# Last stage of a one-core token tower: VectorE's work of neighbouring groups interleaved, the first group's load and addition in halves

## The chip, the cores and the metric

The kernel runs on one core of a Trainium2 chip. The metric is device time in microseconds (us) for one execution. The kernel before was run three times: 390.37, 394.35 and 398.28 us, median 394.35 us. One further execution was recorded by the hardware profiler; every duration below comes from it.

## The reference

Input `x` has 128 sequences of 256 tokens with 128 features. The reference keeps the 16 best tokens of each block of 128, runs a gated retention block on them, then a mixture of experts with two of eight experts for each token, and ends with a layer norm:

```python
h = _L0_tok_ref(x, ...)                      # 4096 tokens are kept
h = h + _L0_attn_ref(_layernorm(h), ...)
h = h + _L0_ffn_ref(_layernorm(h), ...)

# the end of _L0_ffn_ref, x here is the normalised h
combined = jnp.einsum('bskd,bsk->bsd', sel, conf)      # two expert outputs, weighted
return layer_norm(x + combined, out_g, out_b)
```

The last stage of the kernel computes that last `layer_norm` and the last `h +`.

## The kernel before

The 4096 kept tokens are 32 tiles of 128 tokens, and four tiles make a group: `G = 8` groups of `GT = 4` tiles, and `GN = 512` columns. All is in float32. The kernel is written engine by engine, with semaphores set and awaited by hand; each engine executes its instructions in the order in which they stand.

The stages are: choosing tokens, gathering them, the retention block and router, the experts in 71 slots, and the last stage. Each slot ends with GpSimd (POOL) scattering the slot's 128 rows into the DRAM tensor `pairs`, two rows for each token, one per chosen expert (line 404). `x` of the norm is already folded into one of the two, so that the sum of a token's two rows is `x + combined`.

The last stage treats the eight groups like this:

- SP (SyncE) waits until all scatters have landed (line 358), then issues eight loads of 512 KB, one for each group, from `pairs` into `arena`, each with a semaphore `s_load[g]` of its own (line 360).
- TensorE (PE) waits for `s_load[g]` and adds the two rows of each token by two matrix products with the identity, into one of four PSUM banks `pacc[g % 4]`, which is a part of `pscore` (line 1257). The bank of group g is free once ScalarE has normalised group g - 4 (`s_norm4`).
- VectorE (DVE), in `spread_of(g)`, takes the statistics of the four tiles with `bn_stats` (line 646), combines them with `bn_aggr` (line 649), and writes minus the mean and the variance plus epsilon (lines 1005, 1006). Three drains stand in it: after `bn_stats`, after `bn_aggr`, and at the end, where the drain raises `s_stat3`. A drain keeps what follows on VectorE from starting before what precedes is finished.
- POOL raises the variance to the power -0.5 (line 374, `rstd`) and multiplies by minus the mean (line 416, `nm`).
- ScalarE (ACT) writes the normalised rows, four instructions for each group (line 559), into one of two buffers (which the program also calls `actT` and `xnT`); it may do so once the product of group g - 2 is done (`s_mul4`).
- VectorE, in `last_part(g)`, multiplies by the gain `outg` (line 1011) and adds the residual `hsel` (line 1016), into one of two output buffers (`gateT`).
- SP stores each group with one DMA of 256 KB (line 363).

VectorE's order is what the change is about: it takes the statistics of groups 0 and 1 first, and then does in a loop the whole of `spread_of(g + 2)` followed by the whole of `last_part(g)`:

```python
spread_of(0)
spread_of(1)
for g in range(G):
    if g + 2 < G:
        spread_of(g + 2)
    last_part(g)
```

Of the kernel before, what the change touches and what calls it, by code (L numbers as in the profile page):

```python
# [20 lines left out]
ALU = mybir.AluOpType  # L21
# [7 lines left out]
P = 128  # L29
B, S, D = 128, 256, 128  # L30
# [5 lines left out]
GT = 4  # L36
GN = GT * P
G = TILES // GT
# [3 lines left out]
EPS = 1e-5  # L42
# [60 lines left out]
def program(nc, x, tok_w, tok_b, wq, wk, wv, wg, wo, gn_w, gn_b, ffn_wg, w1, b1, w2, b2,  # L103
# [5 lines left out]
    pair_groups = pairs.rearrange("(g j p k) d -> g p j k d", j=GT, p=P, k=2)  # L109

    with ExitStack() as ctx:
        def sb(name, shape, dt=F32):
            return ctx.enter_context(nc.sbuf_tensor(name, shape, dt))
# [4 lines left out]
        def sem(name):  # L118
            return ctx.enter_context(nc.semaphore(name))
# [87 lines left out]
        halves = sb("halves", [P, 2 * GT])  # L207
        var4, rstd4 = sb("var4", [P, 4, GT]), sb("rstd4", [P, 4, GT])
        nm4, minus4 = sb("nm4", [P, 4, GT]), sb("minus4", [P, 4, GT])
        stats3, meanvar3 = sb("stats3", [P, GT, 6]), sb("meanvar3", [P, GT, 2])  # L210

        def by_token(m):
            return m[:, :].rearrange("p (t d) -> p t d", t=GT)
# [50 lines left out]
        s_load = [sem(f"s_load{g}") for g in range(G)]  # L264
        s_acc, s_stat3, s_rs4, s_nm4, s_norm4, s_mul4, s_fin = (sem(n) for n in (
            "s_acc", "s_stat3", "s_rs4", "s_nm4", "s_norm4", "s_mul4", "s_fin"))
        s_out = [sem("s_out0"), sem("s_out1")]
        s_wbig = sem("s_wbig")

# [36 lines left out]
        @block.sync  # L306
        def _(sp):
            def load_chunk(c, lo, hi, done):
                half, k = c // NCH, c % NCH
                if c >= RING:  # L310
                    sp.wait_ge(s_score, c - RING + 1)
                    sp.wait_ge(s_xturn, c - RING + 1)
                sp.dma_start(xring[:, c % RING, lo * D:hi * D],
                             x_chunks[half * P:(half + 1) * P, k, lo * D:hi * D]).then_inc(done, 16)

            load_chunk(0, 0, FIRST, s_first)
            sp.dma_start(tokw[:, :], tok_w[0].partition_broadcast(P)).then_inc(s_x0, 16)
            sp.dma_start(ident, consts[:, C_ID:C_ID + P]).then_inc(s_ident, 16)
            load_chunk(0, FIRST, CH, s_x[0])
            sp.dma_start(tokcol[:, :], tok_w[0].unsqueeze(1)).then_inc(s_ident, 16)  # L320
            for c in range(1, CHUNKS):
                load_chunk(c, 0, CH, s_x[c % RING])
                if c == NCH - 1:
                    sp.dma_start(cst[:, :], consts).then_inc(s_cst, 16)
                    for dst, src in small:
                        sp.dma_start(dst, src).then_inc(s_w, 16)
            sp.wait_ge(s_score, CHUNKS)
            sp.wait_ge(s_xturn, CHUNKS)
            for e in range(E):
                sp.wait_ge(s_norm, e // 2 + 1)  # L330
                sp.dma_start(w1_s[:, e, 0:HID], w1[e]).then_inc(s_wbig, 16)
                sp.dma_start(w2_s[:, e, :, :], w2[e].rearrange("(c p) d -> p c d", p=P)).then_inc(s_wbig, 16)
            sp.dma_start(b2_s[:, :, :], b2.partition_broadcast(P)).then_inc(s_wbig, 16)
            sp.dma_start(outg[:, :], out_g.partition_broadcast(P)).then_inc(s_wbig, 16)
            sp.dma_start(outb[:, :], out_b.partition_broadcast(P)).then_inc(s_wbig, 16)
            sp.wait_ge(s_zrow, 3)
            sp.dma_start(routed[E * REGION:E * REGION + P, :], zrow[:, :]).then_inc(s_ztile, 16)
            sp.wait_ge(s_cnt, 2)
            for e in range(E):
                end = sp.value_load(rowend[0:1, e:e + 1], min_val=0, max_val=E * REGION - P)  # L340
                sp.dma_start(routed[ds(end, P), :], zrow[:, :]).then_inc(s_pad, 16)
            sp.wait_ge(s_tabT, 1)
            for buf in range(ROWBUF):
                sp.wait_ge(s_scat[buf], 16 * 2 * GT * len(range(buf, G, ROWBUF)))
            sp.wait_ge(s_pad, 16 * E)
            sp.wait_ge(s_ztile, 16)

            def load_slot(i, u):
                s = i * XB + u
                row = sp.value_load(table[0:1, ds(s, 1)], min_val=0, max_val=E * REGION)  # L350
                if exists(s - XB, SLOTS):
                    sp.wait_ge(s_xt, s - XB + 1)
                    sp.wait_ge(s_y, s - XB + 1)
                sp.dma_start(xin[:, u, :], routed[ds(row, P), :]).then_inc(s_xin[u], 16)

            repeat(sp, load_slot, SLOTS, XB)
            for u in range(4):
                sp.wait_ge(s_pairs[u], 16 * len(range(u, SLOTS, 4)))
            for g in range(G):
                sp.dma_start(ypair[:, g, :, :, :], pair_groups[g]).then_inc(s_load[g], 16)  # L360
            for g in range(G):
                sp.wait_ge(s_fin, g + 1)
                sp.dma_start(out_groups[g], yo[:, g % 2, :, :]).then_inc(s_out[g % 2], 16)
            for odd in range(2):
                sp.wait_ge(s_out[odd], 16 * (G // 2))
# [198 lines left out]
        def _(dve):  # L564
# [434 lines left out]
                nc.vector.scalar_tensor_tensor(out=yslot[:, u, :], in0=down[s % 2][:, 0:D], scalar=xin[:, s % XB, AT_CONF:AT_CONF + 1],  # L999
                                               in1=biased[:, s % 2, :], op0=ALU.mult, op1=ALU.add).then_inc(s_y, 1)  # L1000

            def spread_of(g):
                dve.wait_ge(s_acc, g + 1)
                statistics(stats3, meanvar3, [pacc[g % 4][:, j * D:(j + 1) * D] for j in range(GT)])
                nc.vector.tensor_scalar(minus4[:, g % 4, :], meanvar3[:, :, 0], -1.0, None, ALU.mult)
                nc.vector.tensor_scalar(var4[:, g % 4, :], meanvar3[:, :, 1], EPS, None, ALU.add)
                dve.drain().then_inc(s_stat3, 1)

            def last_part(g):
                dve.wait_ge(s_norm4, g + 1)  # L1010
                nc.vector.tensor_tensor(yw[g % 2][:, :, :], y[g % 2][:, :, :], outg[:, :].unsqueeze(1).to_broadcast([P, GT, D]),  # L1011
                                        ALU.mult).then_inc(s_mul4, 1)
                dve.wait_ge(s_mul4, g + 1)
                if g >= 2:
                    dve.wait_ge(s_out[g % 2], 16 * (g // 2))
                nc.vector.tensor_tensor(yo[:, g % 2, :, :], yw[g % 2][:, :, :], hsel[:, g * GT:(g + 1) * GT, :],  # L1016
                                        ALU.add).then_inc(s_fin, 1)

            spread_of(0)
            spread_of(1)  # L1020
            for g in range(G):
                if g + 2 < G:
                    spread_of(g + 2)
                last_part(g)

        @block.tensor
        def _(pe):
# [221 lines left out]
                lower(s, expert)  # L1249
                expert = expert_next  # L1250

            for g in range(G):
                pe.wait_ge(s_load[g], 16)
                if g >= 4:
                    pe.wait_ge(s_norm4, g - 3)
                for k in range(2):
                    last = pe.matmul(pacc[g % 4][:, :], ident, ypair[:, g, :, k, :], start=(k == 0), stop=(k == 1))  # L1257
                last.then_inc(s_acc, 1)
# [21 lines left out]
```

## Time and profile before

| what | value |
|---|---|
| median of three runs | 394.35 us (390.37 to 398.28) |
| the profiled execution | 394.68 us |
| its span, first to last instruction | 392.9 us |
| mean granted TensorE clock | 0.867 of full speed |
| VectorE busy | 278.0 us, 71% |
| TensorE matrix products busy | 301.3 us, 77% |
| last stage, first load's issue to the end of the span | 354.89 to 392.9 us |

The span is the time between the first and the last instruction on the core; 1.8 us of the execution lie around it. The change concerns only the last stage, some 38 us. Rows of the timeline give the start of a group of instructions in us from the span's start, the time from the first start to the last end, the engine, the line, the operation with output and input, and how many; what stands in brackets is the idle time of the engine just before and what ended it. Shares of busy time over the whole span say nothing about this stage; it is read in its own window.

### The profile page before, as it was taken

To read this page: it belongs to the slowest core of one execution; us is meant where nothing else is said; L and a number is where in the kernel's file an instruction comes from. 1 tells how busy PE (TensorE), PEld (TensorE's weight loads), DVE (VectorE), ACT (ScalarE), POOL (GpSimd) and SP (SyncE) were. 2 spreads that over 40 slices of the span, in tenths; PEclk is the share of its full clock that TensorE was granted. 3 is DMA by queue.
4 is the path that set the end of the run, shared out by engine and by line. 5 is a ranking of instruction groups with operands and counts; after the bars stand their busy time and mean duration, and the time that the engine had idled before them with its cause. 6 is when DMAs were issued, how large, how long until landed. Compare 5 with 4: busy or idle time off the path is not lost.

```text
span 392.9 us, 11514 instructions
## 1 busy us (share of the span) xinstructions
PE 301.3 (77%) x3353; PEld 263.3 (67%) x3353; DVE 278.0 (71%) x1493; ACT 215.0 (55%) x573; POOL 184.1 (47%) x189
## 2 busy tenths in 40 slices
PE   0896979799898998353106999999999999974920
PEld 0896947567676777252006999999999999962300
DVE  2897799878999898877601666666666666640894
ACT  1221255667988785321004787777777777740452
POOL 3003750067147576667760455555555455550541
PEclk9999998878989897655555999999999999995985
DMA  6999910325435111111312222222222222107623
GB/s 217 425 388 422 403 47 4 88 63 164 124 91 169 37 53 51 41 42 63 97 48 55 59 69 70 69 68 64 70 73 67 63 77 69 51 17 253 201 81 107
DMA packets 35829, 45.38 MB, mean 116 GB/s; under 512 B 6029, under 2 KB 29745, under 8 KB 33856
## 3 DMA queue, kind: packets, MB, share of 16 engines
q1 hardware_dynamic: 30432, 34.11, 26.3%
q0 software_dynamic: 5344, 10.60, 8.5%
q8 instruction: 29, 0.48, 0.5%
q14 instruction: 24, 0.20, 0.2%
HBM read 33.50 MB, written 11.65 MB: 115 GB/s over the span
## 4 chain that ended last, share of the span: by engine, by line
PE 39%; POOL 18%; issue 12%; DVE 5%; DMA 3%; ACT 2%; DVEq 0%; SPq 0%; POOLq 0%; ACTq 0%
PE bank L1226 17%; POOL routed L390 16%; PE pscore L1235 16%; PE bank L1218 2%; PE pscore L1257 2%; ACT xnT L559 1%; POOL hsel L379 1%; DMA arena<-pairs 1%; POOL rstd L374 1%; DVE gateT L1016 1%; DVE stats L646 1%; DMA routed<-xrow,pos 1%; DVE lnT L1011 1%; DMA pairs<-yslot,dest 1%; PE pscore L1150 1%
## 5 line engine op out<-in xcount | busy, mean ns | idle before, releaser
L404 POOL DMA_INDIRECT pairs<-yslot,dest x71 | 73.4, 1034 | 76.0 <-DVE dest L987 72.5
L538 ACT ACTIVATE hid<-bank,w_now 128x128 f32<-128x128 f32 x284 | 81.2, 369 | 30.5 <-PE bank L1226 30.5
L390 POOL DMA_INDIRECT routed<-xrow,pos x64 | 64.9, 1015 | 39.5 <-DVE pos L754 21.9
L1226 PE MATMUL bank<-xT,w_now 128*128 128x128 f32 x568 | 78.6, 283 | 0.5 <-ACT xT L530 0.5
L1235 PE MATMUL pscore<-arena,hid 128*128 x568 | 76.0, 277 | 0.4 <-ACT hid L538 0.4
L1226 PEld LDWEIGHTS bank<-xT,w_now 128*128 128x128 f32 x568 | 70.8, 196 | 2.6 <-issue 1.1
L1235 PEld LDWEIGHTS pscore<-arena,hid 128*128 128x128 f32 x568 | 70.0, 194 | 0.6 <-issue 0.6
L379 POOL DMA_INDIRECT hsel<-x,index x32 | 30.9, 967 | 64.5 <-DVE index L641 55.4
L971 DVE COPY w_now<-arena 128x516 f32 x71 | 30.5, 430 | 32.1 <-issue 25.6
L530 ACT ACTIVATE xT<-bank,lnb,lng 128x128 f32<-128x128 f32 x71 | 33.2, 467 | 29.5 <-PE bank L1218 29.5
L610 DVE CUSTOM_DVE_ANT_0 arena<-arena,tokw 128x128 f32<-128x128 f32 x192 | 41.3, 286 | 8.6 <-DMA tokw<-L_tok_W 4.6
L999 DVE SCALAR_TENSOR_TENSOR yslot<-pscore,xin,biased 128x128 f32<-128x128 f32 x71 | 24.9, 351 | 20.4 <-PE pscore L1235 20.2
L1218 PE MATMUL bank<-ident_s,xin 128*128 128x128 f32 x71 | 20.0, 282 | 21.1 <-DMA xin<-routed 21.1
L994 DVE SCALAR_TENSOR_TENSOR biased<-b_s,xin,kx 128x128 f32<-128x128 f32 x71 | 24.9, 351 | 0.3
L1218 PEld LDWEIGHTS bank<-ident_s,xin 128*128 128x128 f32 x71 | 10.4, 147 | 21.9 <-issue 20.8
L1037 PE MATMUL bank<-ident_s,arena 128*128 128x128 f32 x64 | 16.3, 412 | 10.2 <-DMA tokcol<-L_tok_W 8.9
L1257 PE MATMUL pscore<-arena,ident_s 128*128 128x512 f32 x32 | 16.7, 680 | 8.4 <-DMA arena<-pairs 7.3
L433 ACT ACTIVATE vblk<-pscore 32x512 f32<-32x512 f32 x32 | 18.8, 589 | 6.4 <-PE pscore L1150 6.1
L1071 PEld LDWEIGHTS pscore<-qeo,kT 32*32 32x32 f32 x1024 | 13.6, 104 | 10.3 <-issue 9.7
L988 DVE TENSOR_SCALAR kx<-xin 128x128 f32<-128x128 f32 x71 | 19.8, 279 | 0.2
L1037 PEld LDWEIGHTS bank<-ident_s,arena 128*128 128x128 f32 x64 | 11.8, 220 | 11.4 <-DMA tokcol<-L_tok_W 8.9
L987 DVE CAST dest<-xin 128x1 uint32<-128x1 f32 x71 | 10.2, 144 | 12.6 <-DMA xin<-routed 12.6
(160 smaller groups left out, 543.3 us busy)
## 6 DMA issues: line engine op xcount, KB each, us to landing
arena<-x SPq DMA_DIRECT2D x15, 1024.0 KB, 14.0
xin<-routed SPq DMA_DIRECT2D x71, 65.5 KB, 1.8
arena<-L_ffn_W SPq DMA_DIRECT2D x16, 256.0 KB
arena<-pairs SPq DMA_DIRECT2D x8, 512.0 KB, 7.5
out<-gateT SPq DMA_DIRECT2D x8, 256.0 KB, 2.3
pairs<-yslot,dest POOLq DMA_INDIRECT x71
routed<-xrow,pos POOLq DMA_INDIRECT x64, 2.4
arena<-x SPq DMA_DIRECT2D x1, 768.0 KB, 5.6
```

The lines of the kernel that those rows point to most:

```text
L379: nc.gpsimd.indirect_dma_start(out=hsel[:, t, :], out_offset=None, in_=x_tokens, in_offset=bass.IndirectOffsetOnAxis(ap=index[:, t:t + 1], ...
L390: nc.gpsimd.indirect_dma_start(out=routed, out_offset=bass.IndirectOffsetOnAxis(ap=pos[:, g % ROWBUF, n:n + 1], axis=0), in_=xrow[:, g % R ...
L404: nc.gpsimd.indirect_dma_start(out=pairs, out_offset=bass.IndirectOffsetOnAxis(ap=dest[:, u:u + 1], axis=0), in_=yslot[:, u, :], in_offset ...
L530: nc.scalar.activation(xT[:, u % 2, :], bank[u % 2][:, 0:P], ACT.Identity, scale=lng[:, 0:1], bias=lnb[:, 0:1]).then_inc(s_xTc, 1)
L538: nc.scalar.activation(hid[:, u % 2, c, :], bank[2 + u % 2][:, c * P:(c + 1) * P], ACT.Gelu_apprx_tanh, bias=w1_now[:, u % 2, HID + c:HID ...
L610: last = nc.vector.tensor_tensor_reduce(out=row, in0=row, in1=tokw[:, :], scale=1.0, scalar=0.0, op0=ALU.mult, op1=ALU.add, accum_out=scor ...
L971: nc.vector.tensor_copy(w1_now[:, n % 2, :], w1_s[:, ds(e, 1), :].rearrange("p a b -> p (a b)")).then_inc(s_w1, 1)
L994: nc.vector.scalar_tensor_tensor(out=biased[:, s % 2, :], in0=b2_s[:, ds(expert.pop(0), 1), :].rearrange("p a d -> p (a d)"), scalar=xin[: ...
L1037: last = pe.transpose(turned_x[c % 2][:, t * P:(t + 1) * P], xring[:, c % RING, at * D:(at + 1) * D], ident)
L1218: pe.transpose(bank[n % 2][:, 0:P], xin[:, n % XB, 0:D], ident).then_inc(s_xt, 1)
L1226: last = pe.matmul(bank[2 + n % 2][:, c * P:(c + 1) * P], w1_now[:, n % 2, c * P:(c + 1) * P], xT[:, n % 2, :], start=True, stop=True)
L1235: last = pe.matmul(down[n % 2][:, 0:D], hid[:, n % 2, c, :], w2_s[:, ds(e, 1), c, :].rearrange("p a d -> p (a d)"), start=(c == 0), stop=( ...
```

## The change

In the program, the statistics buffers `stats3` and `meanvar3` are doubled. `spread_of` is split into three functions (`spread3`: the four `bn_stats`; `mean3`: the four `bn_aggr`; `variance3`: the variance first, then minus the mean, which raises `s_stat3`), and `last_part` into two (`scaled`, `summed`). The drains are gone; two new semaphores, `s_spread3` and `s_mean3`, order the three parts. In the loop, the parts of group g + 2 and of group g alternate.

The load of group 0 is issued as two DMAs of 256 KB, the first with the new semaphore `s_half0`, and PE adds group 0 in two halves of 256 columns. `s_acc` is raised once for each half, so VectorE waits for `g + 2`.

```diff
-            for g in range(G):
+            sp.dma_start(ypair[:, 0, 0:GT // 2, :, :], pair_groups[0][:, 0:GT // 2, :, :]).then_inc(s_half0, 16)
+            sp.dma_start(ypair[:, 0, GT // 2:GT, :, :], pair_groups[0][:, GT // 2:GT, :, :]).then_inc(s_load[0], 16)
+            for g in range(1, G):
                 sp.dma_start(ypair[:, g, :, :, :], pair_groups[g]).then_inc(s_load[g], 16)
...
-            def spread_of(g):
-                dve.wait_ge(s_acc, g + 1)
-                statistics(stats3, meanvar3, [pacc[g % 4][:, j * D:(j + 1) * D] for j in range(GT)])
-                nc.vector.tensor_scalar(minus4[:, g % 4, :], meanvar3[:, :, 0], -1.0, None, ALU.mult)
-                nc.vector.tensor_scalar(var4[:, g % 4, :], meanvar3[:, :, 1], EPS, None, ALU.add)
-                dve.drain().then_inc(s_stat3, 1)
+            def spread3(g):
+                dve.wait_ge(s_acc, g + 2)
+                for j in range(GT):
+                    last = nc.vector.bn_stats(stats3[:, g % 2, j, :], pacc[g % 4][:, j * D:(j + 1) * D])
+                last.then_inc(s_spread3, 1)
+
+            def mean3(g):
+                dve.wait_ge(s_spread3, g + 1)
+                for j in range(GT):
+                    last = nc.vector.bn_aggr(meanvar3[:, g % 2, j, :], stats3[:, g % 2, j, :])
+                last.then_inc(s_mean3, 1)
+
+            def variance3(g):
+                dve.wait_ge(s_mean3, g + 1)
+                nc.vector.tensor_scalar(var4[:, g % 4, :], meanvar3[:, g % 2, :, 1], EPS, None, ALU.add)
+                nc.vector.tensor_scalar(minus4[:, g % 4, :], meanvar3[:, g % 2, :, 0], -1.0, None, ALU.mult).then_inc(s_stat3, 1)
...
             for g in range(G):
                 if g + 2 < G:
-                    spread_of(g + 2)
-                last_part(g)
+                    spread3(g + 2)
+                scaled(g)
+                if g + 2 < G:
+                    mean3(g + 2)
+                summed(g)
+                if g + 2 < G:
+                    variance3(g + 2)
...
-            for g in range(G):
+            for half, loaded in enumerate((s_half0, s_load[0])):
+                tiles = slice(half * GT // 2, (half + 1) * GT // 2)
+                pe.wait_ge(loaded, 16)
+                for k in range(2):
+                    last = pe.matmul(pacc[0][:, half * GN // 2:(half + 1) * GN // 2], ident, ypair[:, 0, tiles, k, :],
+                                     start=(k == 0), stop=(k == 1))
+                last.then_inc(s_acc, 1)
+            for g in range(1, G):
                 pe.wait_ge(s_load[g], 16)
```

One round of VectorE's loop in the middle of the last stage is, before, the following; `stats`, `meanvar`, `minus` and `var` are the statistics of a group, `square` is the product with the gain and `gateT` the output buffer:

```order
L646 BN_STATS stats<-pscore 128x6 [waits s_acc]
L646 BN_STATS stats<-pscore 128x6 x3
L649 BN_AGGR meanvar<-stats 128x2 x4
L1005 TENSOR_SCALAR minus<-meanvar 128x4
L1006 TENSOR_SCALAR var<-meanvar 128x4
L1011 TENSOR_TENSOR square<-xnT,outg 128x512 [waits s_norm4]
L1016 TENSOR_TENSOR gateT<-square,hsel 128x512 [waits s_out1,s_mul4]
```

The same round now:

```order
L1009 BN_STATS stats<-pscore 128x6 [waits s_acc]
L1009 BN_STATS stats<-pscore 128x6 x3
L1025 TENSOR_TENSOR square<-xnT,outg 128x512 [waits s_norm4]
L1015 BN_AGGR meanvar<-stats 128x2 [waits s_spread3]
L1015 BN_AGGR meanvar<-stats 128x2 x3
L1032 TENSOR_TENSOR gateT<-square,hsel 128x512 [waits s_out1,s_mul4]
L1020 TENSOR_SCALAR var<-meanvar 128x4 [waits s_mean3]
L1021 TENSOR_SCALAR minus<-meanvar 128x4
```

The product has moved up between `bn_stats` and `bn_aggr`, and the sum between `bn_aggr` and the variance; neighbouring rows now belong to different groups, and the two small operations that release POOL have moved to the end of the round.

On PE, the beginning of the last stage is before (`arena` holds the loaded rows, `ident_s` the identity, `pscore` the banks):

```order
L1257 MATMUL pscore<-arena,ident_s 128x512 [waits s_load0]
L1257 MATMUL pscore<-arena,ident_s 128x512
L1257 MATMUL pscore<-arena,ident_s 128x512 [waits s_load1]
L1257 MATMUL pscore<-arena,ident_s 128x512
L1257 MATMUL pscore<-arena,ident_s 128x512 [waits s_load2]
```

and now:

```order
L1281 MATMUL pscore<-arena,ident_s 128x256 [waits s_half0]
L1281 MATMUL pscore<-arena,ident_s 128x256
L1281 MATMUL pscore<-arena,ident_s 128x256 [waits s_load0]
L1281 MATMUL pscore<-arena,ident_s 128x256
L1289 MATMUL pscore<-arena,ident_s 128x512 [waits s_load1]
L1289 MATMUL pscore<-arena,ident_s 128x512
```

Two products of 512 columns have become four of 256, in the same place, and the first two wait for the first half alone.

## Rows read from the trace of the kernel before

**Rows 1.** Timeline, SP and PE weight loads at the beginning of the last stage.

```profile
354.89 0.38 SPq L360 DMA_DIRECT2D arena<-pairs  x1
...
355.32 1.05 SPq L360 DMA_DIRECT2D arena<-pairs  x2
...
358.58 0.50 PEld L1257 LDWEIGHTS pscore<-arena,ident_s 128*128 128x128 f32 x2 [7.45 <-DMA arena<-pairs]
359.60 0.34 PEld L1257 LDWEIGHTS pscore<-arena,ident_s 128*128 128x128 f32 x1 [0.52 <-issue]
...
363.01 0.34 PEld L1257 LDWEIGHTS pscore<-arena,ident_s 128*128 128x128 f32 x1 [0.52 <-issue]
363.59 0.19 PEld L1257 LDWEIGHTS pscore<-arena,ident_s 128*128 128x128 f32 x1 [0.24 <-issue]
364.02 0.19 PEld L1257 LDWEIGHTS pscore<-arena,ident_s 128*128 128x128 f32 x1 [0.24 <-issue]
```

**Rows 2.** Chain that ended last, pieces up to VectorE's loop: start, length, what.

```profile
354.89 3.65 DMA arena<-pairs
358.54 0.04 issue
358.58 7.76 PE pscore L1257 x12
366.35 0.08 issue
366.43 0.30 DVE stats L646
```

**Rows 3.** Timeline of VectorE, one round of the loop.

```profile
372.72 0.88 DVE L646 BATCH_NORM_STATS2 stats<-pscore 128x6 f32<-128x128 f32 x4
373.67 0.38 DVE L649 BATCH_NORM_AGGREGATE meanvar<-stats 128x2 f32<-128x6 f32 x4
374.13 0.17 DVE L1005 TENSOR_SCALAR minus<-meanvar 128x4 f32<-128x4 f32 x1
374.21 0.16 DVE L1006 TENSOR_SCALAR var<-meanvar 128x4 f32<-128x4 f32 x1
374.49 0.73 DVE L1011 TENSOR_TENSOR lnT<-actT,outg 128x512 f32<-128x512 f32 x1
375.25 0.69 DVE L1016 TENSOR_TENSOR gateT<-lnT,hsel 128x512 f32<-128x512 f32 x1
375.86 0.88 DVE L646 BATCH_NORM_STATS2 stats<-pscore 128x6 f32<-128x128 f32 x4
```

**Rows 4.** Timeline of POOL and ACT: groups 0, 4 and 7.

```profile
365.31 0.20 POOL L416 TENSOR_TENSOR nm<-minus,rstd 128x4 f32<-128x4 f32 x1
...
374.48 1.01 POOL L374 TENSOR_TENSOR rstd<-var,halves 128x4 f32<-128x4 f32 x1 [1.62 <-DVEq L1007]
375.56 0.44 POOL L416 TENSOR_TENSOR nm<-minus,rstd 128x4 f32<-128x4 f32 x1
...
376.04 1.51 ACT L559 ACTIVATE actT<-pscore,nm,rstd 128x128 f32<-128x128 f32 x4 [1.63 <-POOL nm L416]
...
383.91 1.01 POOL L374 TENSOR_TENSOR rstd<-var,halves 128x4 f32<-128x4 f32 x1 [1.62 <-DVEq L1007]
```

**Rows 5.** Chain that ended last, pieces in the loop.

```profile
379.18 1.52 ACT xnT L559 x4
380.70 0.08 issue
380.77 0.74 DVE lnT L1011
```

**Rows 6.** DMA issues: operation, count, KB each, median us to landing.

```profile
xin<-routed SPq DMA_DIRECT2D x71, 65.5 KB, 1.8
...
out<-gateT SPq DMA_DIRECT2D x8, 256.0 KB, 2.3
```

**Rows 7.** Windows: stretch, us, busy by engine (instructions), granted clock, DMA share, GB/s.

```profile
362.40:363.30 0.90, 0.90 (x2) 0.38 (x2) 0.89 (x4) 0.00 (x0) 0.00 (x0) 0.50 1.09 366
363.30:364.60 1.30, 1.30 (x4) 0.58 (x4) 0.62 (x6) 0.00 (x0) 0.42 (x1) 1.00 1.11 351
```

**Rows 8.** Timeline of VectorE at the end of the stage.

```profile
384.68 0.69 DVE L1016 TENSOR_TENSOR gateT<-square,hsel 128x512 f32<-128x512 f32 x1
385.29 0.68 DVE L1011 TENSOR_TENSOR lnT<-actT,outg 128x512 f32<-128x512 f32 x1
386.01 0.69 DVE L1016 TENSOR_TENSOR gateT<-lnT,hsel 128x512 f32<-128x512 f32 x1
387.01 0.69 DVE L1011 TENSOR_TENSOR square<-xnT,outg 128x512 f32<-128x512 f32 x1 [0.31 <-ACT xnT L559]
387.78 0.69 DVE L1016 TENSOR_TENSOR gateT<-square,hsel 128x512 f32<-128x512 f32 x1
```

More of the change, by code:

```diff
@@ L209, in program @@
         nm4, minus4 = sb("nm4", [P, 4, GT]), sb("minus4", [P, 4, GT])
-        stats3, meanvar3 = sb("stats3", [P, GT, 6]), sb("meanvar3", [P, GT, 2])
+        stats3, meanvar3 = sb("stats3", [P, 2, GT, 6]), sb("meanvar3", [P, 2, GT, 2])
         def by_token(m):
@@ L266, in program @@
             "s_acc", "s_stat3", "s_rs4", "s_nm4", "s_norm4", "s_mul4", "s_fin"))
+        s_spread3, s_mean3 = sem("s_spread3"), sem("s_mean3")
+        s_half0 = sem("s_half0")
         s_out = [sem("s_out0"), sem("s_out1")]
@@ L1000, in _, with scaled @@
                                                in1=biased[:, s % 2, :], op0=ALU.mult, op1=ALU.add).then_inc(s_y, 1)
-            def spread_of(g):
-                dve.wait_ge(s_acc, g + 1)
-                statistics(stats3, meanvar3, [pacc[g % 4][:, j * D:(j + 1) * D] for j in range(GT)])
-                nc.vector.tensor_scalar(minus4[:, g % 4, :], meanvar3[:, :, 0], -1.0, None, ALU.mult)
-                nc.vector.tensor_scalar(var4[:, g % 4, :], meanvar3[:, :, 1], EPS, None, ALU.add)
-                dve.drain().then_inc(s_stat3, 1)
-            def last_part(g):
+            def spread3(g):
[12 more added lines that the diff above has]
+                nc.vector.tensor_scalar(minus4[:, g % 4, :], meanvar3[:, g % 2, :, 0], -1.0, None, ALU.mult).then_inc(s_stat3, 1)
+            def scaled(g):
                 dve.wait_ge(s_norm4, g + 1)
@@ L1012, in last_part, with summed @@
                                         ALU.mult).then_inc(s_mul4, 1)
+            def summed(g):
                 dve.wait_ge(s_mul4, g + 1)
@@ L1017, in last_part @@
                                         ALU.add).then_inc(s_fin, 1)
-            spread_of(0)
-            spread_of(1)
+            spread3(0)
+            mean3(0)
+            variance3(0)
+            spread3(1)
+            mean3(1)
+            variance3(1)
             for g in range(G):
                 if g + 2 < G:
-                    spread_of(g + 2)
-                last_part(g)
+                    spread3(g + 2)
[5 more added lines that the diff above has]
+                    variance3(g + 2)
         @block.tensor
```

## The prediction

> **What bounds the kernel now.** The change touches only the last 38 us, so I read the chain that ended last first, and only its part in the last stage. Before VectorE's loop it is simple: the first group's load takes 3.65 us from issue to landing, then PE adds three groups without a pause (12 records, 7.76 us), and VectorE takes up the statistics of group 2 at 366.43 [rows 2]. Until there the stage waits for the load and for PE.
>
> From there I read the timeline of VectorE. One round of the loop starts at 372.72 and the next at 375.86: a period of 3.14 us [rows 3]. The reader should add up the steps between starts: 0.95 from `bn_stats` to `bn_aggr`, 0.46 to minus the mean, 0.08 to the variance, 0.28 to the product, 0.76 to the sum, 0.61 to the next `bn_stats`; no row in the round shows a wait for another engine.
>
> The chain says otherwise at one place, and must not be believed there: it goes through ACT, 379.18 to 380.70, into the product at 380.77 [rows 5]. But that ACT work is group 5's, while the product is group 4's, whose ACT work began at 376.04 and took 1.51, so ended at 377.55 [rows 4]. The normalised rows had been ready for 3.2 us. VectorE's own order sets the period; POOL and ACT fit in beside it.
>
> The end is a latency: the last `rstd` starts at 383.91 [rows 4], and the last sum ends at 387.78 + 0.69 = 388.47 [rows 8], 4.56 us later, through `nm`, ACT, product and sum. After it stand the last store and the end of the program, which the change leaves alone.
>
> **Part 1: the first group in halves.** A 256 KB load is not in the trace. A 65.5 KB load takes 1.8 us to land [rows 6], the 512 KB load 3.65 [rows 2]; the line between them gives 2.6 at 256 KB, an estimate. Bounds: 2.3, which the 256 KB store takes [rows 6], and 3.65, no gain. I take 2.6, from loads on both sides. PE then starts 1.05 us earlier, at about 357.53.
>
> The second half is issued 0.43 later (the distance of the first two issues, 354.89 and 355.32 [rows 1]), so it lands at latest at 358.54 + 0.43 = 358.97. PE needs it later: 0.34 for the first weights, and a half group of four records at half of 0.85 each (at the lower clock, weight loads stand 0.85 apart: 359.60 to 363.01 in four steps [rows 1]) is 1.71, so 359.58. The second half is covered by 0.6 us. The seven later loads each shift by up to 0.43 too; PE takes group 1 at about 361.3, and its load follows the first by at most what its 512 KB need at 351 to 366 GB/s [rows 7], 1.5 us, so lands by 360.5. Covered.
>
> How much of the 1.05 reaches VectorE depends on the clock. Up to about 363.3 the granted clock is 0.50 (1.2 GHz), then 1.00 (2.4 GHz) [rows 7], and weight loads then stand 0.43 apart, 363.59 to 364.02 [rows 1]. If the rise follows PE's start, all 1.05 remains. If it stays at 363.3, the extra 1.05 us are worked at 0.85 a record and save 1.23 records of 0.43: 0.53. I take the middle, **-0.80**; `bn_stats` of group 2 starts at 365.63. VectorE is free by then: before, the first two groups' small operations lay in the gaps while it waited for PE, and they still do.
>
> **Part 2: the loop without drains.** First, what an operation occupies when the next one does not depend on it: minus to variance 0.08 for a duration of 0.17 [rows 3]; sum to `bn_stats` 0.61 for 0.69 [rows 3]; sum to the next product 0.61 for 0.69 [rows 8]. So each gives 0.08 back. The new round: four `bn_stats` 0.88 - 0.08 = 0.80; product 0.73 - 0.08 = 0.65; four `bn_aggr` 0.38 - 0.08 = 0.30; sum 0.61; variance 0.08; minus 0.09. Together 2.53 us.
>
> The waits added are covered: `bn_aggr` stands 0.65 behind the end of issue of `bn_stats`, the variance 0.61 behind `bn_aggr`. The sum stands 0.30 behind the product's slot and needs 0.08 + 0.03 (a product ending at 375.22 releases its sum at 375.25 [rows 3]). For one wait that is only just met I add 0.03: a period of 2.56. Queued behind each waiting instruction is all of VectorE, and POOL, ACT and SP wait for it in turn, so a missed wait costs its full length in every round.
>
> Next, what is late. The statistics of a group used to be ready for POOL 1.65 into its round (372.72 to 374.37 [rows 3]); now they are at the end of the round. From the start of a round: minus ends 0.08 after the round that wrote it, POOL follows 0.11 later (variance ends at 374.37, `rstd` starts at 374.48 [rows 3, 4]), so `rstd` runs 0.19 to 1.20, and `nm` could start at 1.27. `nm` takes 0.20 for group 0, when no long VectorE operation runs, and 0.44 for group 4: it starts in the middle of the sum and ends at 376.00, 0.06 after the sum [rows 3, 4]. So it waits for a running VectorE product or sum. In the new round it meets the product (0.80 to 1.53), so ends at 1.59; ACT works 1.62 to 3.13, and the product of that group may start at 3.16. Its place is at 2.56 + 0.80 = 3.36. It fits, with 0.20 to spare.
>
> From `bn_stats` of group 2 to the last `rstd`: before 383.91 - 366.43 = 17.48. After: six rounds of 2.56 = 15.36, plus 0.19 = 15.55. **-1.93**. Without the 0.03 it would be -2.11.
>
> **Part 3: the end.** The last `rstd` starts at about 381.18. The product of group 6 now falls at about 381.71 and its sum at 382.47 to 383.16; `nm` of group 7 can start at 382.26. It ends with the product at 382.5 or with the sum at 383.2, where the old distance would put it at 382.70. That is -0.2 to +0.5; I carry 0, and 4.56 us to the end as before. Stores: each buffer is reused two rounds, 5.1 us, after its sum, and a store takes 2.3 [rows 6]; not late.
>
> **Sum.** -0.80 - 1.93 = -2.73 us on the profiled execution's 394.68, so 391.95, said as **392.0**. That execution is 0.33 above the median of 394.35, less than the runs differ, so I do not move it.
>
> **A rule that speaks against it.** The trace shows a product or sum holding up `nm`; whether POOL's `rstd` in turn holds up a VectorE product is the question, since `rstd` now runs when the product wants to start. In the trace the sum at 375.25 starts inside `rstd` (374.48 to 375.49) and takes 0.69, as much as the last sum, beside which POOL does nothing [rows 3, 4, 8]; and the product that starts with `rstd` takes 0.73 against 0.68 without it. So it costs some 0.05 at most.
>
> The Trainium skill ("SBUF — State Buffer", the sections "SBUF: two separate sides" and "Who interferes with whom") says that VectorE and GpSimd share a port pair, that whichever starts first keeps it for its whole instruction, and that a VectorE operation with two SBUF inputs is concerned. For `nm` the trace agrees (0.44 against 0.20); for `rstd` its rows do not. By the rule alone the kernel would come out as in rival A.
>
> **Rivals.**
>
> *A: the product waits for `rstd`.* The product would start at 1.20 + 0.03 instead of 0.80: a period of 2.99, six rounds and 0.19 are 18.13, +0.65 against 17.48. With the first part -0.15: 394.5. For it: nowhere before does a product begin well inside an `rstd`. Against it: the sum that does so loses nothing.
>
> *B: slower, `nm` waits for the sum.* If `rstd` is longer, or its end is held up by the product, `nm` meets the sum and ends 0.06 behind it, at 2.50; ACT ends at 4.01, and the product, due at 3.36, comes at 4.07. Every round stretches: with a wait w in each, 4.07 + w = 3.36 + 2w, so w = 0.71, a period of 3.27, and six rounds and 0.19 are 19.81: +2.33, with the first part +1.53: 396.2. It decides from a period of 3.02. For it: `nm` waited for the sum in six of eight groups before. Against it: with such a wait the product moves back, and `nm` finds a free place ahead of it.
>
> *C: the halves bring nothing.* The first half lands no earlier than the whole did. Only part 2 remains: -1.93, 392.8. For it: the bound of 3.65. Against it: smaller transfers land sooner in every row.
>
> **How the numbers follow.** Forecast 0.63, A 0.14, B 0.07, C 0.16. The forecast's own range by its bounds is from 390.9 (-0.3 for 2.3 instead of 2.6, -0.25 for the clock, -0.2 in part 3, -0.18 without the 0.03, some of it together) to 393.3. The cases reach from there to 396.2. The runs of the kernel before lie 4 us on either side of their median, more than all of this, and the new median will be no better known; so I give 388.5 to 396.3. 2% of 394.35 is 7.9 us, about what a measurement of this kernel can tell from no change, and no case comes near it. What is left for faster or slower by more is the scatter: 0.05 faster, 0.02 slower, 0.93 within.
>
> **What would show it.** Right: in the changed profile `bn_stats` of successive groups 2.5 to 2.6 us apart; PE's first addition about 2.6 us after the first load's issue; no idle time of VectorE ended by ACT in the loop; the last sum some 2.7 us earlier after the first load's issue than the 33.58 us of before. Wrong: a gap ahead of the product ended by ACT (rival B), a product that takes over 1 us or starts with the end of `rstd` (A), PE starting 3.6 us after the issue (C), or a period near 3.1 without any gap, which would mean that the 0.08 per operation were not there to be had.

## The result and the profile after

| | before | after |
|---|---|---|
| median of 20 runs each | 394.43 us | 392.31 us |
| lowest to highest | 390.37 to 398.49 us | 388.59 to 397.05 us |
| ratio to before | 1 | 0.9938, 95% interval 0.9912 to 0.9964 |
| profiled execution's span | 392.9 us | 389.6 us |
| first load's issue, from the span's start | 354.89 us | 353.10 us |
| stage: first load's issue to the end of the last sum | 33.58 us | 32.02 us |

The ratio and its interval take from each kernel only the runs within 1.5% of its fastest one, so the ratio is not that of the two medians (0.9946). The predicted 392.0 us was met to 0.3 us, and the kernel is faster by 0.36% to 0.88%. The total came out near the forecast, but two of its terms did not, in opposite directions.

The spans differ by 3.3 us, and only 1.56 of these lie in the last stage. 1.79 lie ahead of the first load's issue, where the two kernels are the same; over all profiles below that issue lies anywhere from 353.1 to 361.3 us, so a span says little about this change. From here on each profile is read from its own first load's issue ("after the issue").

VectorE's timeline after, one round of the loop in order, with the first row of the next:

```profile
371.08 0.88 DVE L1009 BATCH_NORM_STATS2 stats<-pscore 128x6 f32<-128x128 f32 x4
371.88 0.67 DVE L1025 TENSOR_TENSOR lnT<-actT,outg 128x512 f32<-128x512 f32 x1
372.47 0.37 DVE L1015 BATCH_NORM_AGGREGATE meanvar<-stats 128x2 f32<-128x6 f32 x4
372.76 0.66 DVE L1032 TENSOR_TENSOR gateT<-lnT,hsel 128x512 f32<-128x512 f32 x1
373.33 0.16 DVE L1020 TENSOR_SCALAR var<-meanvar 128x4 f32<-128x4 f32 x1
373.41 0.16 DVE L1021 TENSOR_SCALAR minus<-meanvar 128x4 f32<-128x4 f32 x1
373.48 0.88 DVE L1009 BATCH_NORM_STATS2 stats<-pscore 128x6 f32<-128x128 f32 x4
```

The counterpart is [rows 3]. The period is 373.48 - 371.08 = 2.40 us instead of 3.14, and every row starts before the one ahead of it has ended: 371.88 against 371.08 + 0.88 = 371.96, and so on.

POOL's timeline in the same stretch, and ACT's for that group, the counterpart of [rows 4]:

```profile
371.25 1.01 POOL L378 TENSOR_TENSOR rstd<-var,halves 128x4 f32<-128x4 f32 x1 [1.04 <-DVE minus L1021]
372.33 0.28 POOL L420 TENSOR_TENSOR nm<-minus,rstd 128x4 f32<-128x4 f32 x1
...
372.64 1.50 ACT L563 ACTIVATE xnT<-pscore,nm,rstd 128x128 f32<-128x128 f32 x4 [0.90 <-POOL nm L420]
```

`nm` starts while the product runs (371.88 to 372.55) and ends 0.06 after it, at 372.61: 0.28 in place of 0.44. ACT is done at 374.14, and that group's product starts at 374.28. So the margin in front of the product is 0.14 (the working's 3.36 - 3.13 = 0.23).

The beginning of the stage: timeline of SP and of PE's weight loads, counterpart of [rows 1], and the two `bn_stats` that follow:

```profile
353.10 0.38 SPq L361 DMA_DIRECT2D arena<-pairs  x1
353.53 0.46 SPq L362 DMA_DIRECT2D arena<-pairs  x1
...
355.98 3.06 PEld L1281 LDWEIGHTS pscore<-arena,ident_s 128*128 128x128 f32 x8 [6.64 <-DMA arena<-pairs]
360.71 0.50 PEld L1289 LDWEIGHTS pscore<-arena,ident_s 128*128 128x128 f32 x2 [1.67 <-DMA arena<-pairs]
...
363.43 0.34 PEld L1289 LDWEIGHTS pscore<-arena,ident_s 128*128 128x128 f32 x1 [0.52 <-issue]
...
364.78 0.19 PEld L1289 LDWEIGHTS pscore<-arena,ident_s 128*128 128x128 f32 x1 [0.24 <-issue]
```

```profile
364.53 0.89 DVE L1009 BATCH_NORM_STATS2 stats<-pscore 128x6 f32<-128x128 f32 x4 [3.15 <-PE pscore L1289]
...
366.27 0.89 DVE L1009 BATCH_NORM_STATS2 stats<-pscore 128x6 f32<-128x128 f32 x4 [0.17 <-PE pscore L1289]
```

The reader should see the second bracket with a DMA in it: before, PE waited once, for the first load; now it waits again, for group 1's load, which lands 7.56 us after the issue. Group 2's `bn_stats` start 13.17 us after the issue, against 366.43 - 354.89 = 11.54 before [rows 2]. The windows show why the load is late: in the fourth, fifth and sixth us after the issue (last column GB/s) the loads are slower. Before:

```profile
357.89:358.89 1.00, 0.30 (x1) 0.31 (x2) 0.00 (x0) 0.00 (x0) 0.00 (x0) 0.50 1.08 382
358.89:359.89 1.00, 1.00 (x2) 0.48 (x2) 0.00 (x0) 0.00 (x0) 0.00 (x0) 0.50 0.91 264
359.89:360.89 1.00, 1.00 (x2) 0.38 (x2) 0.00 (x0) 0.00 (x0) 0.00 (x0) 0.50 1.01 333
```

After:

```profile
356.10:357.10 1.00, 1.00 (x3) 0.82 (x4) 0.00 (x0) 0.00 (x0) 0.00 (x0) 0.50 0.77 181
357.10:358.10 1.00, 1.00 (x4) 0.81 (x3) 0.00 (x0) 0.00 (x0) 0.00 (x0) 0.50 0.81 230
358.10:359.10 1.00, 1.00 (x3) 0.75 (x3) 0.00 (x0) 0.00 (x0) 0.00 (x0) 0.50 0.91 219
```

The end of VectorE's timeline, counterpart of [rows 8]:

```profile
381.38 0.69 DVE L1025 TENSOR_TENSOR lnT<-actT,outg 128x512 f32<-128x512 f32 x1 [0.61 <-ACT actT L563]
382.11 0.69 DVE L1032 TENSOR_TENSOR gateT<-lnT,hsel 128x512 f32<-128x512 f32 x1
383.71 0.69 DVE L1025 TENSOR_TENSOR square<-xnT,outg 128x512 f32<-128x512 f32 x1 [0.90 <-ACT xnT L563]
384.43 0.69 DVE L1032 TENSOR_TENSOR gateT<-square,hsel 128x512 f32<-128x512 f32 x1
```

From the last `rstd` (380.85) to the end (385.12) it is 4.27 us, 4.56 before.

So the stage splits into +1.63 (beginning), -2.90 (from group 2's `bn_stats` to the last `rstd`: 14.58 against 17.48) and -0.29 (end): -1.56. Two questions were left for the chip: whether the lost beginning belongs to the halves or to chance, and which part of the new loop gives what.

### The profile page after: what moved, and what is told of

The parts are those of the page before. It is cut to its first block, busy times and chain, and to the rows that moved or that the text cites. A ratio compares the mean times of both kernels' runs of the same rounds, so it can differ in the third digit from the quotient of the medians.

```text
span 389.6 us, 11499 instructions
## 1 busy us (share of the span) xinstructions
PE 300.9 (77%) x3357; PEld 263.3 (68%) x3357; DVE 275.3 (71%) x1493; ACT 214.5 (55%) x573; POOL 182.5 (47%) x189
## 4 chain that ended last, share of the span: by engine, by line
PE 37%; POOL 20%; issue 13%; DVE 5%; DMA 3%; SPq 1%; ACT 0%; POOLq 0%; ACTq 0%; DVEq 0%
PE bank L1251 17%; POOL routed L394 16%; PE pscore L1260 16%; POOL hsel L383 4%; PE bank L1243 2%; DMA arena<-pairs 2%; PE pscore L1289 1%; DVE stats L1009 1%; DVE gateT L1032 1%; DMA routed<-xrow,pos 1%; DMA pairs<-yslot,dest 1%; DVE meanvar L1015 1%; DMA xin<-routed 0%; DVE square L1025 0%; ACT xnT L563 0%
## 5 line engine op out<-in xcount | busy, mean ns | idle before, releaser
L394 POOL DMA_INDIRECT routed<-xrow,pos x64 | 64.1, 1002 | 41.0 <-DVE pos L758 23.3
L1260 PE MATMUL pscore<-arena,hid 128*128 x568 | 75.1, 275 | 0.4 <-ACT hid L542 0.4
L1260 PEld LDWEIGHTS pscore<-arena,hid 128*128 128x128 f32 x568 | 69.2, 192 | 0.6 <-issue 0.6
L1096 PE MATMUL pscore<-qeo,kT 32*32 32x64 f32 x1024 | 16.3, 220 | 3.8 <-ACT kT L484 3.7
```

The costliest lines, as they stand in the source:

```text
L394: nc.gpsimd.indirect_dma_start(out=routed, out_offset=bass.IndirectOffsetOnAxis(ap=pos[:, g % ROWBUF, n:n + 1], axis=0), in_=xrow[:, g % R ...
L1096: last = pe.matmul(pair_scores[rows, j, t, :], kT[heads, tokens], qeo[heads, t, :, rows], start=True, stop=True)
L1260: last = pe.matmul(down[n % 2][:, 0:D], hid[:, n % 2, c, :], w2_s[:, ds(e, 1), c, :].rearrange("p a d -> p (a d)"), start=(c == 0), stop=( ...
```

## The experiments

Theory 1: the halves make the loads behind them late, and that gives back what the earlier start brings. Theory 2: the late load was chance in one run.

**e1_loop_only: the new loop, the halves undone.**

```diff
-            sp.dma_start(ypair[:, 0, 0:GT // 2, :, :], ...).then_inc(s_half0, 16)
-            sp.dma_start(ypair[:, 0, GT // 2:GT, :, :], ...).then_inc(s_load[0], 16)
-            for g in range(1, G):
+            for g in range(G):
                 sp.dma_start(ypair[:, g, :, :, :], pair_groups[g]).then_inc(s_load[g], 16)
...
-                dve.wait_ge(s_acc, g + 2)
+                dve.wait_ge(s_acc, g + 1)
```

> VectorE's new loop alone; group 0 is loaded and added whole, as before. Stage time means first load's issue to the end of the last sum: 33.58 us before, 32.02 with the whole change, where group 2's statistics began 13.17 us after the issue (11.54 before) and the loop's period was 2.40 us. Theory 1 (the halves slow the loads behind them: PE waits for group 1, its clock rises later): statistics of group 2 at 11.5, period 2.40, stage 30.4, time 3.2 us under before and 1.6 under the whole change. Theory 2 (the late load was chance in the one profiled run, the halves gain their 0.8): the same stage of 30.4 here, but the time is 0.8 us above the whole change.

Measured: ratio to before 0.9883 (0.9831 to 0.9934). Its first issue is at 356.25, group 2's `bn_stats` at 367.77, 11.52 after it; the last sum ends 30.38 after it. The statistics on VectorE, from group 2 on:

```profile
367.77 0.89 DVE L1006 BATCH_NORM_STATS2 stats<-pscore 128x6 f32<-128x128 f32 x4
...
370.18 0.88 DVE L1006 BATCH_NORM_STATS2 stats<-pscore 128x6 f32<-128x128 f32 x4
...
372.58 0.88 DVE L1006 BATCH_NORM_STATS2 stats<-pscore 128x6 f32<-128x128 f32 x4
```

The period is 2.40. Both numbers of the stage are as theory 1 had them; theory 2 had the same stage, and the medians decide nothing between them (391.0 here, 392.31 for the whole change, each beside other runs of the kernel before).

**e2_halves_only: the halves with the old loop.**

```diff
+            sp.dma_start(ypair[:, 0, 0:GT // 2, :, :], ...).then_inc(s_half0, 16)
+            sp.dma_start(ypair[:, 0, GT // 2:GT, :, :], ...).then_inc(s_load[0], 16)
-            for g in range(G):
+            for g in range(1, G):
...
             def spread_of(g):
-                dve.wait_ge(s_acc, g + 1)
+                dve.wait_ge(s_acc, g + 2)
```

> The halves alone, with VectorE's old loop and drains. Theory 1: statistics of group 2 about 13.2 us after the first load's issue, stage 35.2, time 1.6 us above before. Theory 2: statistics of group 2 at 10.7, stage 32.8, time 0.8 us under before. Period 3.14 by both.

Measured: ratio 0.9975 (0.9936 to 1.0014). Weight loads of PE, first issue at 357.12:

```profile
359.86 3.06 PEld L1259 LDWEIGHTS pscore<-arena,ident_s 128*128 128x128 f32 x8 [6.49 <-DMA arena<-pairs]
365.11 0.50 PEld L1267 LDWEIGHTS pscore<-arena,ident_s 128*128 128x128 f32 x2 [2.19 <-DMA arena<-pairs]
```

The halves are added from 2.74 on, but group 1 only from 7.99 on, after another wait. Group 2's `bn_stats` come at 13.32, the stage is 35.38, the period 3.15: theory 1's numbers for this profile. The time, however, shows no loss: theory 1's +1.6 us (1.0041) lies just outside the interval, theory 2's -0.8 (0.998) in it.

**after_again: the whole change, unaltered.**

> The whole change once more, for a second profile of its beginning. Theory 1: the load of group 1 again lands some 6.6 us after its own issue (4.7 before), PE waits for it, statistics of group 2 at about 13.2 us after the first issue. Theory 2: PE goes from group 0 to group 1 without waiting for the load, statistics of group 2 at about 10.7.

Measured: PE starts at 2.88, waits for group 1's load, which lands at 7.0 (6.0 us after its own issue), and group 2's `bn_stats` come at 11.48. The load is late as theory 1 says; the rest of the loss is not there. The granted clock (third column from the end) rises 8.5 us after the issue here:

```profile
363.32:363.82 0.50, 0.50 (x2) 0.33 (x1) 0.25 (x3) 0.00 (x0) 0.13 (x1) 0.50 1.10 367
363.82:364.32 0.50, 0.50 (x2) 0.19 (x1) 0.00 (x0) 0.00 (x0) 0.50 (x1) 0.98 1.09 346
```

In the first profile it rises 11.3 us after the issue, at 364.42:

```profile
363.10:364.10 1.00, 1.00 (x2) 0.34 (x1) 0.00 (x0) 1.00 (x4) 0.00 (x0) 0.50 1.10 350
364.10:365.10 1.00, 1.00 (x3) 0.45 (x2) 0.57 (x3) 0.23 (x1) 0.00 (x0) 0.84 1.09 346
```

**e12_whole_change and e11_loop_only: both once more, on one chip.** The kernels are those of after_again and e1_loop_only.

> The whole change for comparison with the loop alone, and a third profile of its beginning. If the late load of group 1 belongs to the halves: PE waits for it again (it lands 7 us or more after the first issue), and the statistics of group 2 begin at 11.5 to 13.2. If it does not: PE goes on without waiting and they begin at 10.7.

> VectorE's new loop alone once more, beside the whole change on the same chip. If the halves cost time on the whole: stage 30.4 as in the first look and a median 0.5 to 1.6 us under the whole change. If they cost nothing on the whole: medians within 0.5 us of each other.

Measured: ratios 0.9895 (0.9849 to 0.994) for the whole change and 0.9896 (0.9856 to 0.9936) for the loop alone: no difference is seen, and intervals of some 1.6 us on either side would not show one of 0.5 us. In the profile of the whole change PE again waits for group 1's load, at 7.03, but its clock rises just then, 7.1 us after the issue, and group 2's `bn_stats` come at 10.79. For the loop alone they come at 11.21 (clock at 7.9), stage 30.13.

So over four profiles with the halves PE starts 0.8 to 1.0 us earlier and always waits for group 1's load, until 7.0 to 8.0; with a whole load it goes on to group 1 at 7.3 without a wait. At most 0.3 us of the earlier start is left, and in two profiles PE is 0.3 to 0.7 us later than with a whole load. The landings say the same more plainly: group 1's load lands 7.0 to 7.9 us after the first issue in all five profiles with both halves on SP's queue and the later loads not held (these four and e9 below), and 5.0 to 5.2 after it in all seven with a whole first load (before, e1, e3, e4, e10, e11, e13). Beyond that the beginning goes by the clock: group 2 at 13.17, 13.32, 11.48 and 10.79 with halves, where the clock rose at 11.3, 11.1, 8.5 and 7.1; at 11.54, 11.52, 11.21 and 10.90 with a whole load (before, e1, e11, e3), where it rose at 8.4, 8.5, 7.9 and 7.3. The two late rises fell on the two longest pauses of PE ahead of group 1 (0.9 and 1.5 us, against 0.4 and 0.6 in the others). Two pairs of profiles support that the pause was the cause. In the first profile and in e11 the clock fell 1.1 us after the issue, and in e2 and e9 0.8 us after it; with the pause it rose at 11.3 and 11.1, but at 7.9 (e11) and 7.7 (e9), where PE worked on without one, although PE had started 0.8 to 1.0 us later there. No run changed the pause alone, so this stays likely and not shown.

**e9_load_halves: the load in halves, PE adds the group whole.**

```diff
-            for half, loaded in enumerate((s_half0, s_load[0])):
...
+            pe.wait_ge(s_half0, 16)
+            for g in range(G):
                 pe.wait_ge(s_load[g], 16)
```

> The whole change, but PE waits for both halves and adds group 0 whole: only the load is in halves. If the two transfers themselves slow the ones behind them: the data rate falls again below 250 GB/s from 3 us after the first issue for some 2.5 to 3.5 us, and the load of group 1 lands 7.0 us or more after the first issue. If it is PE's work on halves (more weight loads) that takes something from the transfers: the rate dips only for the 1 us at 4 to 5 us, as with whole loads, and the load of group 1 lands at about 5.7.

Measured, windows of the fourth, fifth and sixth us after its first issue (358.39):

```profile
361.39:362.39 1.00, 0.22 (x1) 0.25 (x2) 0.00 (x0) 0.00 (x0) 0.00 (x0) 0.50 0.84 237
362.39:363.39 1.00, 1.00 (x2) 0.48 (x3) 0.00 (x0) 0.00 (x0) 0.00 (x0) 0.50 0.84 249
363.39:364.39 1.00, 1.00 (x2) 0.44 (x2) 0.00 (x0) 0.00 (x0) 0.00 (x0) 0.50 0.74 226
```

The rate falls as with the whole change, and PE waits for group 1 until 7.33. The transfers do it, not PE's work on halves.

**e6_act_half: the first half on ScalarE's DMA queue.**

```diff
-            sp.dma_start(ypair[:, 0, 0:GT // 2, :, :], ...).then_inc(s_half0, 16)
...
             repeat(act, slot, SLOTS, 4)
+            for u in range(4):
+                act.wait_ge(s_pairs[u], 16 * len(range(u, SLOTS, 4)))
+            act.dma_start(ypair[:, 0, 0:GT // 2, :, :], ...).then_inc(s_half0, 16)
```

> The whole change, but the first half is issued by ScalarE's DMA queue, so SyncE issues one transfer less and all others 0.4 us earlier. If the lateness comes from the order of transfers on SyncE's one queue: no long dip, load of group 1 by 6 us after the first issue, PE goes on to group 1 without waiting, statistics of group 2 at about 10.7. If it comes from two small transfers as such, on whatever queue: the dip stays and the load of group 1 lands at 7 or later.

Measured: 368, 333 and 355 GB/s in the same three us, so no long dip, which speaks for the order on SyncE's one queue and against two small transfers on whatever queue (one profile). Group 1's load lands at 5.39, and PE goes from group 0 to group 1 (6.74) without waiting. But the first half, now issued together with the second, lands at 3.55, no earlier than a whole load; group 2's `bn_stats` come at 10.91 with a clock that rose at 7.4. That is where a whole load with a clock that rose at 7.3 had them (e3, 10.90): here the halves neither gain nor lose.

**e7_hold_back: loads 2 to 7 only after group 0's second half.**

```diff
             for g in range(1, G):
+                if g == 2:
+                    sp.wait_ge(s_load[0], 16)
```

> The whole change, but SyncE waits for group 0's second half before it issues the loads of groups 2 to 7. If the load of group 1 is late because the later ones share the engines with it: it lands by 5.5 us after the first issue and PE does not wait for it; the statistics of group 2 then wait for the load of group 2, issued at about 3.7 and landing at about 7.5, and begin at 11 or before. If it is late by itself: it still lands at 7 or later.

Measured, weight loads of PE, first issue at 353.75:

```profile
356.64 3.06 PEld L1283 LDWEIGHTS pscore<-arena,ident_s 128*128 128x128 f32 x8 [6.65 <-DMA arena<-pairs]
359.79 0.76 PEld L1291 LDWEIGHTS pscore<-arena,ident_s 128*128 128x128 f32 x2
...
362.58 0.30 PEld L1291 LDWEIGHTS pscore<-arena,ident_s 128*128 128x128 f32 x2 [0.82 <-DMA arena<-pairs]
```

No wait ahead of group 1 any more; its load lands at 5.39. So it is late only with the later loads queued behind it (one profile). Group 2 is waited for instead. Its `bn_stats` come at 10.85, clock at 7.5, stage 29.75. The rate is low here too, 247 and 245 GB/s in the fifth and sixth us, but these two numbers say little: by the windows ahead of them only some 0.2 MB of group 1's load was left, and the held loads were issued from 3.57 on. What in the transfers makes the rate fall behind the two small ones is not settled.

**e3_old_order: semaphores for the drains, the old order, a whole load.**

```diff
                 if g + 2 < G:
                     spread3(g + 2)
-                scaled(g)
-                if g + 2 < G:
                     mean3(g + 2)
-                summed(g)
-                if g + 2 < G:
                     variance3(g + 2)
+                scaled(g)
+                summed(g)
```

> Group 0 whole; the drains replaced by the semaphores of the change, but the order kept: all of a group's statistics, then all of the other group's product and sum. If the drains themselves cost the time (0.04 and 0.05 more than a semaphore between dependent parts, and 0.20 ahead of the product, which then follows the small operations without a gap): period 2.85, last rstd 15.9 us behind group 2's statistics, stage 1.6 us under before's 33.58. If it is the interleaving that counts, because each dependent step waits as long on a semaphore as on a drain: period 3.1, stage 0.3 under before.

Measured: ratio 0.9889 (0.9818 to 0.996). Timeline of VectorE and POOL:

```profile
372.74 0.88 DVE L1006 BATCH_NORM_STATS2 stats<-pscore 128x6 f32<-128x128 f32 x4
...
373.66 0.38 DVE L1012 BATCH_NORM_AGGREGATE meanvar<-stats 128x2 f32<-128x6 f32 x4
374.07 0.17 DVE L1017 TENSOR_SCALAR var<-meanvar 128x4 f32<-128x4 f32 x1
374.15 0.17 DVE L1018 TENSOR_SCALAR minus<-meanvar 128x4 f32<-128x4 f32 x1
374.22 0.69 DVE L1022 TENSOR_TENSOR square<-xnT,outg 128x512 f32<-128x512 f32 x1
374.39 1.38 POOL L375 TENSOR_TENSOR rstd<-var,halves 128x4 f32<-128x4 f32 x1 [1.16 <-DVE minus L1018]
374.94 0.69 DVE L1029 TENSOR_TENSOR gateT<-square,hsel 128x512 f32<-128x512 f32 x1
```

The period is 2.81 (the next `bn_stats` start at 375.55), 2.85 was expected; the last `rstd` starts 15.71 behind group 2's `bn_stats` (15.9 expected). Taking the drains away gives 0.33 of the 0.74 us a round, mostly ahead of the product, which now follows minus after 0.07; the interleaving gives the other 0.41, where `bn_aggr`, variance and sum no longer stand right behind what they wait for. From group 2's `bn_stats` to the end it is 22.04 before, 20.60 here and 18.86 with the interleaving (e1).

**e4_warm: the loop alone, and PE kept busy in its pause.**

```diff
+            for k in range(WARM):                     # WARM = 7
+                pe.matmul(bank[k % 2][:, :], ident, cst[:, 0:GN], start=True, stop=True)
             for g in range(G):
                 pe.wait_ge(s_load[g], 16)
```

> VectorE's new loop, group 0 whole, and seven products of 512 columns of constants with the identity on PE between the last expert slot and the first addition, into a bank that nobody reads any more (about 6.0 us at the higher clock, in a pause of 7.3). If the beginning is bound by the low clock: granted clock 1.00 at the first addition, groups 0 and 1 take 1.72 us each, the statistics of group 2 begin about 9.1 us after the first load's issue (11.5 without), then bound by the landing of group 2's load at 7.1; stage 28.5 against 30.4, time 2 us under the new loop alone. If the clock falls all the same, or the loads are the bound: statistics of group 2 at 11.5 and no gain.

Measured: ratio 0.9899 (0.9848 to 0.9949). The granted clock is 1.00 until 25.3 us after the issue, and groups 0 and 1 are added by 7.4; but PE then waits 2.04 us for group 2's load, which lands 8.57 after the issue. Group 2's `bn_stats` come at 10.63, stage 29.48. Half the expected gain: with the clock up, the loads are the bound. They slow down here too, without any halves: 214, 243 and 290 GB/s in the fifth to seventh us.

**e10_warm_hold and e13_warm_hold: the same, and SP holds the load of group g until that of group g - 3 has landed** (one kernel, run in two comparisons).

```diff
             for g in range(G):
+                if g >= 3:
+                    sp.wait_ge(s_load[g - 3], 16)
                 sp.dma_start(ypair[:, g, :, :, :], pair_groups[g]).then_inc(s_load[g], 16)
```

> The new loop alone, the seven products that hold PE's clock, and SyncE issues the load of group g from the third on only after the load of group g - 3 has landed. If the beginning of e4_warm was bound by group 2's load sharing the engines with five later ones (it landed 8.6 us after the first issue): it lands by 7.2, the statistics of group 2 begin at about 9.1 (10.63 there, 11.52 with the loop alone), stage 28.0, time 2 us or more under the loop alone. If the loads are slow whatever waits behind them, or the held loads come too late for groups 3 to 7: statistics of group 2 at 10.6 or VectorE's period above 2.45, stage 29.5 or more.

> The version of e10_warm_hold once more, for its time and a second profile. If its earlier beginning reaches the end: stage 28.0 to 28.6 again, against 30.1 and 30.4 for the loop alone, and a ratio to before near 0.985. If the 2 us of the stage are lost in time elsewhere: stage as before, but a ratio of 0.989 to 0.990 as the loop alone has.

Measured, VectorE in e13_warm_hold, first issue at 353.09:

```profile
358.75 0.89 DVE L1009 BATCH_NORM_STATS2 stats<-pscore 128x6 f32<-128x128 f32 x4 [8.77 <-PE pscore L1284]
360.47 0.89 DVE L1009 BATCH_NORM_STATS2 stats<-pscore 128x6 f32<-128x128 f32 x4
362.19 0.89 DVE L1009 BATCH_NORM_STATS2 stats<-pscore 128x6 f32<-128x128 f32 x4
364.94 0.88 DVE L1009 BATCH_NORM_STATS2 stats<-pscore 128x6 f32<-128x128 f32 x4
367.34 0.88 DVE L1009 BATCH_NORM_STATS2 stats<-pscore 128x6 f32<-128x128 f32 x4
```

Group 2 at 9.10, one longer round of 2.75, then 2.40; the stage is 28.30 in both profiles, 5.3 us under before and about 2 under the loop alone. The ratios are 0.9845 (0.9782 to 0.9908) and 0.996 (0.9914 to 1.0006), the medians 390.57 and 392.1 us, where the loop alone has 391.0 twice. The second ratio is neither the 0.985 nor the 0.989 to 0.990 that was expected. The stage is shorter, that is shown; that the kernel is faster than the loop alone is not, since the time ahead of the stage varies by more.

## Why the prediction was right, point by point

**Part 2, the loop** (-1.93; measured -2.90). The mechanism held: no wait of VectorE in the loop, POOL and ACT just in time, the period set by VectorE's own operations. The terms for what an operation occupies were too large. The steps between starts in the new round are 0.80, 0.59, 0.29, 0.57, 0.08 and 0.07, against 0.80, 0.65, 0.30, 0.61, 0.08 and 0.09 in the working. The product was taken with the 0.73 of [rows 3], which it needs when `rstd` starts beside it; it takes 0.67 now. The 0.03 for a wait that is only just met was not needed. That makes 2.40 in place of 2.56, six times.

**Part 1, the halves** (-0.80; measured +1.63, then -0.06 and -0.75 in two more profiles of the same kernel, each against the 11.54 of the one profile before; three other profiles with a whole first load and nothing else changed on PE or in the loads, e1, e3 and e11, lie between 10.90 and 11.52). PE's start came at 2.88 where 2.6 was estimated. The step that failed is "Covered" for group 1's load, put at 5.6 us after the issue at latest. It lands at 7.6 in the first profile and at 7.0 in the other two; in the first the loads move at 181 to 230 GB/s for 3 us, not at the 351 to 366 of [rows 7]. That rate came from a stretch 7.5 to 9.7 us after the issue. But the slowest us of the beginning before, 264 GB/s, would still have said "covered" (512 KB in 2.0 us, so 361.0 against 361.3): that the split itself slows the loads was not in the working. The clock, taken between two bounds, went beyond both: it rose at 11.3, later than in [rows 7] by 2.9. Of the +1.63, by estimate, some 0.5 is group 1's later start and 1.2 the clock: it stays low for 2.4 us more of PE's work, at 0.85 a record instead of 0.43.

**Part 3, the end** (0; measured -0.29, within its -0.2 to +0.5 but for 0.09). The product of group 6 waits 0.61 for ACT and starts at 381.38; `nm` runs 381.94 to 382.14 and ends 0.07 after the product, so it misses the sum, as in the better of the two cases.

**The sum**: -2.73 predicted and -1.56 in this profile's stage, with errors of +2.43, -0.97 and -0.29. The medians differ by 2.12. That 392.0 fits 392.31 so well is part luck: part 2 gave more than it was put at, and part 1 gave nothing. In two more profiles of the same kernel the stage is 30.34 and 29.66 us, 3.24 and 3.92 shorter than before's one, and in the comparison of e12 its median is 4.23 under that of before (390.83 and 395.06). Nor does the range tell the mechanism: 388.5 to 396.3 holds all the rivals' times and no change as well. What bears the mechanism out are the rows. Of the four signs of being right only the one without a number came true, no idle time of VectorE ended by ACT in the loop; the others missed theirs: the period is 2.40 (2.5 to 2.6 said), PE starts at 2.88 (2.6), and the last sum comes 1.56 earlier (2.7). None of the signs of being wrong came in the loop or at its beginning. Two slips in the working change nothing: with all its lower bounds together the range begins at 391.0, not 390.9, and in rival B ACT ends at 4.04, not 4.01, as the 4.07 behind it has it.

**Rivals.** A falls: a product starts 0.63 into `rstd` (371.88, 371.25) and takes 0.67. The other way round POOL is held: `nm` takes 0.28 and ends 0.06 after the product that it started in, and in e3 an `rstd` that starts 0.17 into a product takes 1.38 in place of 1.01. The Trainium skill ("SBUF — State Buffer", "SBUF: two separate sides") has the rule that whichever starts first keeps the shared ports for its whole instruction. For POOL against VectorE the trace does not agree with it here; for VectorE against POOL it does. B falls: `nm` waited for the product, and no round has a gap. C had the right outcome for the wrong reason: the first half does land earlier, by 0.8, but it buys nothing.

**Chances.** The change of 0.62% is far from 2%, as said of every case.

## What to carry to other kernels

In a loop on one engine, put an independent operation between each producer and its consumer, and order them by semaphores: here the drains cost 0.33 and the places right behind a producer 0.41 of 3.14 us a round. Before a first transfer is cut to start work earlier, ask when the ones behind it land. The rate of a stretch where the queue runs at full speed does not tell it, and here the slower beginning of the queue in the trace before did not tell it either: only a run with the split load did. Where the time ahead of a stage varies by more than the change is worth, read the stage from its own first event, and say separately what the whole time shows.

## What was not expected of the hardware

- Behind two loads of 256 KB on SyncE's queue the loads moved at 170 to 245 GB/s on average over the fourth to sixth us, in five profiles of five (the whole change three times, e2, e9). With a whole first load it was 324 to 330 (before, e1, e11), but 303 in e3 and 278 in e4, and 345 with the later loads held (e10, e13); with one half on ScalarE's queue 352. So a slow stretch is not the halves' own: with a whole first load it comes in the fifth us and costs group 2's load, with the halves it comes in the fourth and costs group 1's.
- An `rstd` that starts 0.17 us into a product takes 1.38 us (e3), one that starts 0.01 ahead of it 1.01 [rows 3, 4]. The longer one ends 0.86 after the product. The product itself takes 0.73 in the second case, and 0.67 to 0.69 in all others of before, the first profile after and e3.
